# Layer 1 of a two-layer graph network on one core: value products in two bursts, small steps on GpSimd, a chained minimum

## The chip, the core and the metric

One core of a Trainium2 chip runs the whole program. The time is that of the device, in microseconds; smaller is better. Engines: TensorE (PE in the rows, PEld its weight loads), VectorE (DVE), ScalarE (ACT), GpSimd (POOL), and SyncE (SP), which issues the DMAs here.

## The reference, cut to what matters

x is (8, 2048, 128) in float32, adj (8, 2048, 2048). Layer 0 is a graph attention with four kinds of edge. Layer 1, which the change touches, is a masked attention with four heads of 32 columns, whose mask is that of the first graph:

```python
mask = jnp.where(adj[0] == 0, -1e9, 0.0)
qkv = x @ in_proj_w.T + in_proj_b
q, k, v = heads(q), heads(k), heads(v)            # 4 heads of 32
scores = einsum('bhnd,bhmd->bhnm', q, k) / sqrt(32) + mask
attn = softmax(scores, axis=-1)
out = einsum('bhnm,bhmd->bhnd', attn, v)
out = out.transpose(0, 2, 1, 3).reshape(B, N, E) @ out_w.T + out_b
x = layernorm(x + out)
```

## The kernel before, in words

Layer 0 runs first and leaves in DRAM the projected queries and keys (kept_stacks), the values and x (kept_x1v) and layer 1's mask in bfloat16 (kept_mask1). Layer 1 (layer1, L857) goes over TILES = 128 tiles of 128 rows, 16 for each of 8 batches. One step handles one tile, and in it four heads; each engine has its own instruction stream, in the order written out by hand in its step, and the streams meet in semaphores alone. Almost all steps run in a hardware loop over two tiles at a time (p is the parity of the tile).

The stages of a head h of tile i:

- score (L1043), TensorE: q against keys into scores in PSUM, in two halves of 1024 columns. Scores run two heads ahead of the turns, so in head 2 of tile i those of head 0 of tile i + 1 are computed.
- masked (L1184), VectorE: for each half, t = scores + mask, with the half's maximum into part_max; then negate (L1196) makes neg_max of the two maxima. It goes two heads ahead as well.
- probabilities (L1140), ScalarE: t = exp(t + neg_max) over 2048 columns in place, with the row sums into row_sum, one head ahead of the turns.
- turn (L1056), TensorE: the 16 blocks of 128x128 of t are transposed, in four groups of four, into blocks in PSUM. blocks has room for two groups, so the turns of group g wait until the copy of group g - 2 is done, and those of groups 0 and 1 for copies 2 and 3 of the head before.
- copy_blocks, ScalarE (L1147) and VectorE (L1201): each group from blocks to pt. COPIES (L911) is "ADAA" for each head: VectorE copies group 1, ScalarE the groups 0, 2 and 3. ScalarE's order in a head is: copy of group 0, exponential of the next head, copies of groups 2 and 3.
- values (L1072), TensorE: the products of v with the turned probabilities pt of the tile before, i - 1, all four heads side by side in 32-column strips of av. It is cut in four groups over the columns m; group h stands at the end of head h.

Around these, once a tile: the row sums of tile i - 1 are inverted and widened to 128 columns (invert, L1214, VectorE, in head 0), turned by TensorE behind the turns of head 0 (turn_wide, L1088), copied to inv_t by ScalarE in head 1; av is divided (divide, L1206, VectorE, head 0 of the next tile); project (L1096) multiplies by w_out at the end of head 1; VectorE adds res (add_residual, L1222, head 2), takes the moments (L1228, L1232, heads 2 and 3) and adds epsilon (L1236). GpSimd takes the root by a power (root, L1028), VectorE normalizes at the end of head 3 (finish_norm, L1246), and SP stores the tile. GpSimd also makes res = x1 + b_out (residual, L1022). Its order is residual(i), root(i - 2), and VectorE waits in finish_norm(i - 2) for that root.

SP's order in a step (L974): store of tile i - 3, the four loads of the next queries, in the last tile of a batch each followed by the keys of the next batch for that head, then x1, then the mask of tile i + 2.

## Time and profile before

| | us |
|---|---|
| median of 3 runs | 3492.84 (3488.04 to 3495.16) |
| the profiled execution's span | 3489.9 |
| TensorE busy | 3346.2 |
| ScalarE busy | 2902.0 |
| VectorE busy | 2692.1 |
| GpSimd busy | 645.9 |

Busy shares are means over both layers; layer 1 fills the last three fifths of the span. To read what a tile of layer 1 waits for, take the timeline of one tile, which repeats almost to the nanosecond, and look in brackets for the idle time of an engine ahead of an instruction and for what ended it. A line in the timeline merges neighbours of one kind: x8 are eight weight loads.

### The profile page before, as it was taken

The numbers are of one execution on the slowest core, as the hardware profiler recorded it, in microseconds if no ns is written. First come the engines' busy times: TensorE is split into PE (matmuls) and PEld (weight loads), VectorE is DVE, ScalarE is ACT, GpSimd is POOL, SyncE is SP. The second block draws the span as 40 slices with busy tenths as digits, with TensorE's granted clock in tenths as the row PEclk, the third lists the DMA queues.
The fourth block names the chain that finished last, engine by engine and source line by source line (L and its number), as shares of the span: only waits on it lengthen the run. The fifth ranks groups of instructions, "written<-read, shape, count | busy, mean of one in ns | idle before, by whom it ended". The sixth has DMA issues, their size and how long they took to land.

```text
span 3489.9 us, 111341 instructions
## 1 busy us (share of the span) xinstructions
PE 3346.2 (96%) x36119; PEld 2787.2 (80%) x36246; DVE 2692.1 (77%) x6181; ACT 2902.0 (83%) x4108; POOL 645.9 (19%) x1419
## 2 busy tenths in 40 slices
PE   6999999999999997999999999999999999999999
PEld 5788888888888886788788788787787787887887
DVE  5766666666666664888888888888888888888887
ACT  5777877787778785899899899899898898898997
POOL 2433333333334343000000000000000000000000
PEclk9999999999999998999999999999999999999999
DMA  6877777777677765313213213213213213213211
GB/s 212 256 229 224 221 231 209 234 214 231 199 241 205 243 201 151 93 52 77 77 52 80 74 57 80 68 57 81 67 57 85 64 56 85 64 55 87 69 50 37
DMA packets 506579, 447.28 MB, mean 128 GB/s; under 512 B 52849, under 2 KB 462961, under 8 KB 490097
## 3 DMA queue, kind: packets, MB, share of 16 engines
q1 hardware_dynamic: 506480, 446.25, 44.2%
q8 instruction: 27, 0.44, 0.1%
q14 instruction: 72, 0.58, 0.1%
HBM read 325.72 MB, written 120.32 MB: 128 GB/s over the span
## 4 chain that ended last, share of the span: by engine, by line
PE 56%; issue 3%; DMA 0%; DVE 0%; SPq 0%; ACT 0%; POOL 0%; DVEq 0%; POOLq 0%
PE l_blocks_ L1068 27%; PE l_av_ L1084 15%; PE l_scores_ L1052 13%; PE l_misc_ L1099 2%; PE l_misc_ L1093 0%; DMA l_keys_<-kept_stacks 0%; DVE l_pt_ L1203 0%; POOL l_rstd_ L1030 0%; SPq L937 0%; ACT l_t_ L1144 0%; DMA l_q_<-kept_stacks 0%; ACT l_pt_ L1149 0%; DVE l_z_ L1225 0%; SPq L944 0%; DVE l_t_ L1192 0%
## 5 line engine op out<-in xcount | busy, mean ns | idle before, releaser
L1192 DVE CUSTOM_DVE_ANT_0 l_t_<-l_scores_,l_mask_ 128x1024 f32<-128x1024 f32 x1024 | 1221.6, 1213 | 42.9 <-DMA l_mask_<-kept_mask 20.1
L1068 PE MATMUL l_blocks_<-c_ident,l_t_ 128*128 128x128 f32 x8192 | 1177.5, 276 | 33.8 <-DVE l_pt_ L1203 31.8
L1068 PEld LDWEIGHTS l_blocks_<-c_ident,l_t_ 128*128 128x128 f32 x8192 | 923.5, 141 | 297.0 <-ACT l_pt_ L1149 176.5
L1149 ACT ACTIVATE l_pt_<-l_blocks_ 128x512 f32<-128x512 f32 x1536 | 855.2, 591 | 231.7 <-PE l_blocks_ L1068 231.6
L1144 ACT ACTIVATE l_t_<-l_t_,l_neg_max_ 128x2048 f32<-128x2048 f32 x512 | 1023.7, 1999 | 23.9 <-DVE l_neg_max_ L1198 23.7
L1052 PE MATMUL l_scores_<-l_keys_,l_q_ 96*128 96x512 f32 x2048 | 735.1, 440 | 25.6 <-DMA l_keys_<-kept_stacks 23.3
L1084 PE MATMUL l_av_<-l_pt_,l_v_ 128*32 128x128 f32 x16384 | 558.8, 278 | 0.0
L515 PE MATMUL l_av_<-l_xv_,l_pt_ 128*128 128x128 f32 x4096 | 533.0, 278 | 0.7 <-DVE l_pt_ L748 0.7
L1203 DVE COPY l_pt_<-l_blocks_ 128x512 f32<-128x512 f32 x512 | 354.0, 691 | 192.3 <-PE l_blocks_ L1068 191.0
L515 PEld LDWEIGHTS l_av_<-l_xv_,l_pt_ 128*128 128x128 f32 x4096 | 487.1, 192 | 12.0 <-DVE l_pt_ L748 0.9
L1084 PEld LDWEIGHTS l_av_<-l_pt_,l_v_ 128*32 128x32 f32 x16384 | 420.2, 110 | 87.3 <-issue 86.5
L474 PE MATMUL l_scores_<-l_xt_,l_q_ 128*128 128x512 f32 x1536 | 423.9, 412 | 4.5 <-issue 3.0
L728 DVE CUSTOM_DVE_ANT_0 l_t_<-l_scores_,l_t_ 128x1024 f32<-128x1024 f32 x256 | 313.2, 1224 | 108.7 <-ACT l_t_ L612 108.5
L612 ACT ACTIVATE l_t_<-l_scores_ 128x1024 f32<-128x1024 f32 x256 | 262.5, 1025 | 128.5 <-PE l_scores_ L480 128.4
L1052 PEld LDWEIGHTS l_scores_<-l_keys_,l_q_ 96*128 96x128 f32 x2048 | 310.8, 192 | 29.8 <-issue 27.1
L617 ACT ACTIVATE l_pt_<-l_blocks_ 128x512 f32<-128x512 f32 x384 | 215.7, 598 | 133.8 <-PE l_blocks_ L492 133.6
L1026 POOL TENSOR_TENSOR l_res_<-l_x_,c_b_out 128x128 f32<-128x128 f32 x128 | 58.8, 460 | 1443.6 <-DVE l_z_ L1225 1178.9
L474 PEld LDWEIGHTS l_scores_<-l_xt_,l_q_ 128*128 128x128 f32 x1536 | 274.1, 192 | 51.1 <-issue 5.6
L492 PE MATMUL l_blocks_<-c_ident,l_t_ 128*128 128x128 f32 x2048 | 289.8, 275 | 0.0
L624 ACT ACTIVATE l_t_<-l_t_,l_neg_max_ 128x2048 f32<-128x2048 f32 x128 | 256.4, 2003 | 28.6 <-DVE l_neg_max_ L743 28.6
L634 ACT ACTIVATE l_junk_<-l_adj_,c_minus 128x2048 bf16<-128x2048 int32 x128 | 255.5, 1996 | 0.1
L492 PEld LDWEIGHTS l_blocks_<-c_ident,l_t_ 128*128 128x128 f32 x2048 | 237.2, 142 | 17.1 <-issue 0.2
(82 smaller groups left out, 2613.6 us busy)
## 6 DMA issues: line engine op xcount, KB each, us to landing
l_adj_<-adj SPq DMA_DIRECT2D x128, 1024.0 KB, 6.0
l_mask_<-kept_mask SPq DMA_DIRECT2D x128, 512.0 KB, 3.5
kept_stacks<-l_qk_ SPq DMA_DIRECT2D x384, 128.0 KB, 5.1
kept_xt<-l_prep_ SPq DMA_DIRECT2D x127, 256.0 KB, 6.1
l_q_<-kept_stacks SPq DMA_DIRECT2D x1536, 16.0 KB, 1.6
l_keys_<-kept_stacks SPq DMA_DIRECT2D x96, 256.0 KB, 5.4
l_q_<-kept_xt SPq DMA_DIRECT2D x128, 128.0 KB, 4.3
kept_x1v<-l_x1v_ SPq DMA_DIRECT2D x128, 128.0 KB, 5.4
```

Source lines behind the costliest of these rows:

```text
L474: nc.tensor.matmul(scores[:, at:at + BANK], q[p][:, q_part, :], xt[buf][:, x_part, at:at + BANK], start=(s == 0), stop=False)
L492: last = nc.tensor.transpose(blocks[:, (g % 2) * BANK + k * P:(g % 2) * BANK + (k + 1) * P], t[p][:, m * P:(m + 1) * P], c["ident"][:])
L515: last = nc.tensor.matmul(av[:, 0:D], pt[:, m, :], xv[buf][:, m, :], start=(m == 0), stop=(m == NT - 1))
L612: nc.scalar.activation(dst[:, h * HALF:(h + 1) * HALF], scores[:, h * HALF:(h + 1) * HALF], ACT.Relu, scale=1.0 / LEAKY - 1.0).then_inc(sl ...
L728: nc.vector.tensor_tensor_reduce(out=dst[:, cols], in0=scores[:, cols], in1=dst[:, cols], scale=LEAKY, scalar=-3.0e38, op0=ALU.add, op1=AL ...
L1052: last = nc.tensor.matmul(scores[:, at:at + BANK], q[:, h, :], keys[:, h, at:at + BANK], start=True, stop=True)
L1068: last = nc.tensor.transpose(blocks[:, (g % 2) * BANK + k * P:(g % 2) * BANK + (k + 1) * P], t[:, h, m * P:(m + 1) * P], c["ident"][:])
L1084: last = nc.tensor.matmul(av[lanes, 0:P], v[:, m, lanes], pt[p][:, h, m, :], start=(m == 0), stop=(m == NT - 1))
L1144: nc.scalar.activation(t[:, h, :], t[:, h, :], ACT.Exp, bias=neg_max[:, h:h + 1], accum_out=row_sum[p][:, h:h + 1]).then_inc(prob_done, 1)
L1149: nc.scalar.activation(pt[p][:, h, g * BLOCKS:(g + 1) * BLOCKS, :].rearrange("p m n -> p (m n)"), blocks[:, (g % 2) * BANK:(g % 2 + 1) * B ...
L1192: nc.vector.tensor_tensor_reduce(out=t[:, h, cols], in0=scores[:, cols], in1=mask[p][:, cols], scale=1.0, scalar=-3.0e38, op0=ALU.add, op1 ...
L1203: nc.vector.tensor_copy(pt[p][:, h, g * BLOCKS:(g + 1) * BLOCKS, :].rearrange("p m n -> p (m n)"), blocks[:, (g % 2) * BANK:(g % 2 + 1) * ...
```

## The change

Five edits, all in layer 1. (1) In the TensorE stream the value products of groups 0 and 1 stand together at the end of head 1, those of groups 2 and 3 at the end of head 3; heads 0 and 2 have none. (2) COPIES becomes "ADAD" for head 2: VectorE copies group 3 there, between the two masked halves. (3) masked writes the negative, t = -(scores + mask), and takes minima; the second half starts from the minimum of the first (part_min) and leaves the minimum over both in neg_max, so negate goes; the exponential gets scale = -1, and waits for part_done in place of neg_max_done. (4) The reciprocal of the row sums (as a power of -1), their widening, the epsilon and the normalization go from VectorE to GpSimd, whose order is now: widen(i - 1), norm(i - 2), residual(i). (5) With them go VectorE's waits on rstd_done and prob_done; add_residual now waits for the norm of the tile before, which still reads z.

```diff
@@ -79,7 +79,7 @@
     c = dict(
         ident=sb("ident", [P, P]), a=sb("a", [D, KINDS]), w_qkv=sb("w_qkv", [D, 3 * D]), w_out=sb("w_out", [D, D]),
         b_qk=sb("b_qk", [D, 2]), b_q=sb("b_q", [D, 1]), b_v=sb("b_v", [P, D]), b_out=sb("b_out", [P, D]),
-        half=sb("half", [P, 1]), minus1=sb("minus1", [P, 1]), high=sb("high", [P, 1]), ones=sb("ones", [P, 1]),
+        half=sb("half", [P, 1]), minus1=sb("minus1", [P, 1]), inverse=sb("inverse", [P, HEADS]), high=sb("high", [P, 1]), ones=sb("ones", [P, 1]),
         general=sb("general", [1, 1], I32),
     )
     loaded = hold.enter_context(nc.semaphore("loaded"))
@@ -105,6 +105,7 @@
             pool.memset(c["ident"][:], 0.0).then_inc(made, 1)
             pool.memset(c["half"][:], -0.5)
             pool.memset(c["minus1"][:], -1.0)
+            pool.memset(c["inverse"][:], -1.0)
             pool.memset(c["high"][:], 0.0)
             pool.memset(c["ones"][:], 1.0)
             pool.wait_ge(made, 1)
@@ -874,7 +875,7 @@
         v = sb("v", [P, NT, D])
         mask = pair(sb, "mask", [P, N], BF16)
         t = sb("t", [P, HEADS, N])
-        part_max = sb("part_max", [P, HEADS, 2])
+        part_min = sb("part_min", [P, HEADS])
         neg_max = sb("neg_max", [P, HEADS])
         row_sum = pair(sb, "row_sum", [P, HEADS])
         pt = pair(sb, "pt", [P, HEADS, NT, P])
@@ -900,7 +901,7 @@
         keys_loaded = [sem(f"keys_loaded{h}") for h in range(HEADS)]
         v_loaded = [sem(f"v_loaded{g}") for g in range(GROUPS)]
         mask_loaded, x1_loaded, out_stored = pair(sem, "mask_loaded"), pair(sem, "x1_loaded"), pair(sem, "out_stored")
-        scored, part_done, neg_max_done, prob_done = (sem(s) for s in ("scored", "part_done", "neg_max_done", "prob_done"))
+        scored, part_done, prob_done = (sem(s) for s in ("scored", "part_done", "prob_done"))
         turned, pt_act, pt_dve, av_done = (sem(s) for s in ("turned", "pt_act", "pt_dve", "av_done"))
         inv_done, wide_done, wide_turned, inv_t_done, o_done = (sem(s) for s in (
             "inv_done", "wide_done", "wide_turned", "inv_t_done", "o_done"))
@@ -908,7 +909,7 @@
             "projected", "res_done", "z_done", "stats_done", "mv_done", "eps_done", "rstd_done", "normed_done"))
 
 
-        COPIES = ("ADAA",) * HEADS
+        COPIES = ("ADAA", "ADAA", "ADAD", "ADAA")
         LAG = 3
 
         def copied(i, h, g):
@@ -1019,24 +1020,59 @@
 
             @block.gpsimd
             def _(pool):
+                spares = [pool.alloc_register(f"l1_spare{k}") for k in range(2)]
+
+                def ahead(*values):
+
+                    for spare, value in zip(spares, values):
+                        if not static(value):
+                            pool.reg_mov(spare, pool.to_reg(value))
+                    return [value if static(value) else spare for spare, value in zip(spares, values)]
+
                 def residual(i, p, n):
                     pool.wait_ge(x1_loaded[p], 16 * n)
                     if not (static(i) and i < 2):
                         pool.wait_ge(z_done, i - 1)
                     nc.gpsimd.tensor_tensor(res[p][:], x1[p][:], c["b_out"][:], ALU.add).then_inc(res_done, 1)
 
-                def root(i):
+                def widen(i, p):
+                    pool.wait_ge(prob_done, i * HEADS + HEADS)
+                    nc.gpsimd.tensor_tensor(inv_sum[:], row_sum[p][:], c["inverse"][:], ALU.pow).then_inc(inv_done, 1)
+                    inverted, read = ahead(i + 1, i)
+                    pool.wait_ge(c["made"], 2)
+                    pool.wait_ge(inv_done, inverted)
+                    if not (static(i) and i == 0):
+                        pool.wait_ge(wide_turned, read)
+                    nc.gpsimd.tensor_copy(inv_wide[:], inv_sum[:].unsqueeze(2).broadcast_to([P, HEADS, HD])).then_inc(wide_done, 1)
+
+                def norm(i, p, n):
+                    wait_apart(pool, c, mv_done, i + 1)
+                    nc.gpsimd.tensor_scalar(var_eps[:], mean_var[:, 1:2], EPS, None, ALU.add).then_inc(eps_done, 1)
                     pool.wait_ge(eps_done, i + 1)
                     nc.gpsimd.tensor_tensor(rstd[:], var_eps[:], c["half"][:], ALU.pow).then_inc(rstd_done, 1)
-
-                residual(0, 0, 1)
-                residual(1, 1, 1)
-                with pool.Fori(1, TILES // 2) as g:
+                    rooted, stored = ahead(i + 1, 16 * (n - 1))
+                    pool.wait_ge(c["made"], 2)
+                    pool.wait_ge(rstd_done, rooted)
+                    if not (static(i) and i < 2):
+                        pool.wait_ge(out_stored[p], stored)
+                    nc.gpsimd.tensor_scalar(normed[p][:], z[:], mean_var[:, 0:1], rstd[:], ALU.subtract,
+                                            ALU.mult).then_inc(normed_done, 1)
+
+                def step(i, p, n):
+                    if not (static(i) and i == 0):
+                        widen(i - 1, 1 - p)
+                    if not (static(i) and i < 2):
+                        norm(i - 2, p, n - 1)
+                    residual(i, p, n)
+
+                for i in range(4):
+                    step(i, i % 2, i // 2 + 1)
+                with pool.Fori(2, TILES // 2) as g:
                     for p in range(2):
-                        residual(g * 2 + p, p, g + 1)
-                        root(g * 2 + (p - 2))
-                root(TILES - 2)
-                root(TILES - 1)
+                        step(g * 2 + p, p, g + 1)
+                widen(TILES - 1, 1)
+                norm(TILES - 2, 0, TILES // 2)
+                norm(TILES - 1, 1, TILES // 2)
 
             @block.tensor
             def _(pe):
@@ -1113,7 +1149,8 @@
                         turn(i, h, 3)
                         if h == 0 and not (static(i) and i == 0):
                             turn_wide(i - 1)
-                        if not (static(i) and i == 0):
+                        if h % 2 and not (static(i) and i == 0):
+                            values(i - 1, 1 - p, h - 1)
                             values(i - 1, 1 - p, h)
                         if h == 1 and not (static(i) and i < 2):
                             project(i - 2)
@@ -1138,10 +1175,10 @@
             @block.scalar
             def _(act):
                 def probabilities(i, p, h):
-                    act.wait_ge(neg_max_done, i * HEADS + (h + 1))
+                    act.wait_ge(part_done, i * (2 * HEADS) + (2 * h + 2))
                     if h == 0 and not (static(i) and i < 2):
                         act.wait_ge(inv_done, i - 1)
-                    nc.scalar.activation(t[:, h, :], t[:, h, :], ACT.Exp, bias=neg_max[:, h:h + 1],
+                    nc.scalar.activation(t[:, h, :], t[:, h, :], ACT.Exp, bias=neg_max[:, h:h + 1], scale=-1.0,
                                          accum_out=row_sum[p][:, h:h + 1]).then_inc(prob_done, 1)
 
                 def copy_blocks(i, p, h, g):
@@ -1188,15 +1225,13 @@
                     if half == 0 and not (static(i) and i == 0):
                         dve.wait_ge(turned, i * (HEADS * GROUPS) + ((h + 1) * GROUPS - HEADS * GROUPS))
                     wait_apart(dve, c, scored, i * (2 * HEADS) + (2 * h + half + 1))
+                    if half == 1:
+                        dve.wait_ge(part_done, i * (2 * HEADS) + (2 * h + 1))
                     cols = slice(half * HALF, (half + 1) * HALF)
                     nc.vector.tensor_tensor_reduce(
-                        out=t[:, h, cols], in0=scores[:, cols], in1=mask[p][:, cols], scale=1.0, scalar=-3.0e38,
-                        op0=ALU.add, op1=ALU.max, accum_out=part_max[:, h, half:half + 1]).then_inc(part_done, 1)
-
-                def negate(i, h):
-                    dve.wait_ge(part_done, i * (2 * HEADS) + (2 * h + 2))
-                    nc.vector.tensor_scalar(neg_max[:, h:h + 1], part_max[:, h, 0:1], part_max[:, h, 1:2], -1.0,
-                                            ALU.max, ALU.mult).then_inc(neg_max_done, 1)
+                        out=t[:, h, cols], in0=scores[:, cols], in1=mask[p][:, cols], scale=-1.0,
+                        scalar=part_min[:, h:h + 1] if half else 3.0e38, op0=ALU.add, op1=ALU.min,
+                        accum_out=(neg_max if half else part_min)[:, h:h + 1]).then_inc(part_done, 1)
 
                 def copy_blocks(i, p, h, g):
                     dve.wait_ge(turned, i * (HEADS * GROUPS) + (h * GROUPS + g + 1))
@@ -1211,17 +1246,11 @@
                         dve.wait_ge(projected, i)
                     nc.vector.tensor_tensor(o_t[:], av[:, 0:P], inv_t[:], ALU.mult).then_inc(o_done, 1)
 
-                def invert(i, p):
-                    dve.wait_ge(prob_done, i * HEADS + HEADS)
-                    nc.vector.reciprocal(inv_sum[:], row_sum[p][:]).then_inc(inv_done, 1)
-                    dve.wait_ge(inv_done, i + 1)
-                    if not (static(i) and i == 0):
-                        dve.wait_ge(wide_turned, i)
-                    nc.vector.tensor_copy(inv_wide[:], inv_sum[:].unsqueeze(2).broadcast_to([P, HEADS, HD])).then_inc(wide_done, 1)
-
                 def add_residual(i, p):
                     dve.wait_ge(projected, i + 1)
                     dve.wait_ge(res_done, i + 1)
+                    if not (static(i) and i == 0):
+                        dve.wait_ge(normed_done, i)
                     nc.vector.tensor_tensor(z[:], misc[:, P:2 * P], res[p][:], ALU.add).then_inc(z_done, 1)
 
 
@@ -1232,23 +1261,6 @@
                 def gather_moments(i):
                     wait_apart(dve, c, stats_done, i + 1)
                     nc.vector.bn_aggr(out=mean_var[:], in_=stats[:]).then_inc(mv_done, 1)
-
-                def add_eps(i):
-                    dve.wait_ge(mv_done, i + 1)
-                    nc.vector.tensor_scalar(var_eps[:], mean_var[:, 1:2], EPS, None, ALU.add).then_inc(eps_done, 1)
-
-                def norm(i, p):
-                    add_residual(i, p)
-                    moments(i)
-                    gather_moments(i)
-                    add_eps(i)
-
-                def finish_norm(i, p, n):
-                    dve.wait_ge(rstd_done, i + 1)
-                    if not (static(i) and i < 2):
-                        dve.wait_ge(out_stored[p], 16 * (n - 1))
-                    nc.vector.tensor_scalar(normed[p][:], z[:], mean_var[:, 0:1], rstd[:], ALU.subtract,
-                                            ALU.mult).then_inc(normed_done, 1)
 
                 def step(i, p, g):
                     for h in range(HEADS):
@@ -1258,8 +1270,6 @@
                         if h == 0:
                             if not (static(i) and i < 2):
                                 divide(i - 2)
-                            if not (static(i) and i == 0):
-                                invert(i - 1, 1 - p)
                         behind = not (static(i) and i < 2)
                         if behind and h == 2:
                             add_residual(i - 2, p)
@@ -1270,20 +1280,14 @@
                             masked(*ahead[:3], 0, ahead[3])
                         if behind and h == 2:
                             moments(i - 2)
-                        if behind and h == 3:
-                            add_eps(i - 2)
                         for k in mine[1:]:
                             copy_blocks(i, p, h, k)
                         if more:
                             masked(*ahead[:3], 1, ahead[3])
-                            negate(ahead[0], ahead[2])
-                        if behind and h == 3:
-                            finish_norm(i - 2, p, g)
 
                 for h in range(2):
                     for half in range(2):
                         masked(0, 0, h, half, 1)
-                    negate(0, h)
                 for i in range(4):
                     step(i, i % 2, i // 2)
                 with dve.Fori(2, TILES // 2 - 1) as g:
@@ -1291,13 +1295,11 @@
                         step(g * 2 + p, p, g)
                 step(TILES - 2, 0, TILES // 2 - 1)
                 step(TILES - 1, 1, TILES // 2 - 1)
-                divide(TILES - 2)
-                invert(TILES - 1, 1)
-                norm(TILES - 2, 0)
-                finish_norm(TILES - 2, 0, TILES // 2)
-                divide(TILES - 1)
-                norm(TILES - 1, 1)
-                finish_norm(TILES - 1, 1, TILES // 2)
+                for i in (TILES - 2, TILES - 1):
+                    divide(i)
+                    add_residual(i, i % 2)
+                    moments(i)
+                    gather_moments(i)
 
 
 def program(nc, io, out):
```

## Rows read from the trace of the kernel before

**Rows 1.** The page, busy time of each engine
```profile
PE 3346.2 (96%) x36119; PEld 2787.2 (80%) x36246; DVE 2692.1 (77%) x6181; ACT 2902.0 (83%) x4108; POOL 645.9 (19%) x1419
```

**Rows 2.** Timeline (start us, us, engine line), first weight loads of each head
```profile
2399.05 0.91 PEld L1068 LDWEIGHTS l_blocks_<-c_ident,l_t_ 128*128 128x128 f32 x8
2402.96 0.86 PEld L1068 LDWEIGHTS l_blocks_<-c_ident,l_t_ 128*128 128x128 f32 x8 [0.20 <-ACT l_pt_ L1149]
...
2406.83 0.86 PEld L1068 LDWEIGHTS l_blocks_<-c_ident,l_t_ 128*128 128x128 f32 x8 [0.20 <-ACT l_pt_ L1149]
...
2410.80 0.86 PEld L1068 LDWEIGHTS l_blocks_<-c_ident,l_t_ 128*128 128x128 f32 x8 [0.20 <-ACT l_pt_ L1149]
...
2414.87 0.91 PEld L1068 LDWEIGHTS l_blocks_<-c_ident,l_t_ 128*128 128x128 f32 x8
```

**Rows 3.** Timeline of head 3: ScalarE, and TensorE's value products
```profile
2403.66 0.60 ACT L1149 ACTIVATE l_pt_<-l_blocks_ 128x512 f32<-128x512 f32 x1 [0.31 <-PE l_blocks_ L1068]
2404.16 2.00 ACT L1144 ACTIVATE l_t_<-l_t_,l_neg_max_ 128x2048 f32<-128x2048 f32 x1
...
2405.82 0.81 PEld L1084 LDWEIGHTS l_av_<-l_pt_,l_v_ 128*32 128x32 f32 x32 [0.17 <-issue]
2406.14 1.08 ACT L1149 ACTIVATE l_pt_<-l_blocks_ 128x512 f32<-128x512 f32 x2
```

**Rows 4.** Timeline of the layer's first heads, without value products
```profile
1407.82 0.86 PEld L1068 LDWEIGHTS l_blocks_<-c_ident,l_t_ 128*128 128x128 f32 x8 [0.58 <-ACT l_t_ L1144]
...
1411.69 0.86 PEld L1068 LDWEIGHTS l_blocks_<-c_ident,l_t_ 128*128 128x128 f32 x8 [0.84 <-ACT l_t_ L1144]
```

**Rows 5.** Timeline: the projection's load in head 1; the layer's last products
```profile
2414.65 0.30 PEld L1099 LDWEIGHTS l_misc_<-c_w_out,l_o_t_ 128*128 128x128 f32 x2 [0.20 <-issue]
...
3478.26 3.43 PEld L1084 LDWEIGHTS l_av_<-l_pt_,l_v_ 128*32 128x32 f32 x128
```

**Rows 6.** Timeline of head 2 on VectorE
```profile
2400.24 0.69 DVE L1203 COPY l_pt_<-l_blocks_ 128x512 f32<-128x512 f32 x1 [0.90 <-PE l_blocks_ L1068]
...
2402.18 0.29 DVE L1230 BATCH_NORM_STATS2 l_stats_<-l_z_ 128x6 f32<-128x128 f32 x1
2402.39 1.21 DVE L1192 CUSTOM_DVE_ANT_0 l_t_<-l_scores_,l_mask_ 128x1024 f32<-128x1024 f32 x1
```

**Rows 7.** Groups by line, 1950 to 2425 us (busy, mean ns, idle before)
```profile
L1198 DVE TENSOR_SCALAR l_neg_max_<-l_part_max_ 128x1 f32<-128x1 f32 x118 | 25.2, 214 | 4.2
L1030 POOL TENSOR_TENSOR l_rstd_<-l_var_eps_,c_half 128x1 f32<-128x1 f32 x30 | 16.5, 551 | 128.8 <-DVE l_var_eps_ L1238 128.8
L1026 POOL TENSOR_TENSOR l_res_<-l_x_,c_b_out 128x128 f32<-128x128 f32 x30 | 13.8, 460 | 323.5 <-DVE l_z_ L1225 281.3 <-DMA l_x_<-kept_x1v 42.1
```

**Rows 8.** Timeline around the first batch boundary
```profile
1643.23 0.34 SPq L972 DMA_DIRECT2D out<-l_normed_  x1
...
1656.87 1.08 SPq L968 DMA_DIRECT2D l_x_<-kept_x1v  x1
...
1658.48 0.86 PEld L1068 LDWEIGHTS l_blocks_<-c_ident,l_t_ 128*128 128x128 f32 x8 [0.20 <-issue]
...
1663.27 0.45 POOL L1026 TENSOR_TENSOR l_res_<-l_x_,c_b_out 128x128 f32<-128x128 f32 x1 [21.08 <-DMA l_x_<-kept_x1v]
...
1664.27 0.35 DVE L1250 TENSOR_SCALAR l_normed_<-l_z_,l_mean_var_,l_rstd_ 128x128 f32<-128x128 f32 x1 [5.24 <-POOL l_rstd_ L1030]
...
1665.52 0.71 PEld L1068 LDWEIGHTS l_blocks_<-c_ident,l_t_ 128*128 128x128 f32 x4 [5.00 <-DVE l_pt_ L1203]
...
1668.64 0.89 PEld L1068 LDWEIGHTS l_blocks_<-c_ident,l_t_ 128*128 128x128 f32 x8 [0.38 <-issue]
```

**Rows 9.** Stretches: length, busy time by engine, granted clock, DMA share, GB/s
```profile
1412.00:1414.00 2.00, 0.79 (x8) 0.54 (x6) 1.17 (x4) 1.68 (x3) 0.00 (x0) 1.00 0.46 108
1416.00:1417.00 1.00, 1.00 (x8) 0.97 (x7) 1.00 (x3) 0.49 (x2) 0.00 (x0) 0.58 0.14 33
1666.00:1668.00 2.00, 2.00 (x28) 1.59 (x31) 1.86 (x4) 0.77 (x2) 0.00 (x0) 0.50 0.09 25
```

## The prediction

> **What bounds the kernel now.** I read the busy times first. TensorE is busy 96% of the span, ScalarE 83%, VectorE 77%, GpSimd 19% [rows 1]. That looks like a kernel bound by TensorE, in which two things should pay: fewer switches between kinds of matmul, and less work for the other engines. Busy shares don't say which wait ends last, so I went on to the timeline of one tile of layer 1, the only layer that the change touches (the turns of its second head start at 1407.82 [rows 4], so it fills some 2,080 us of the span).
>
> I take as the start of a head the first weight load of its turns (L1068). One tile has starts at 2399.05 (head 2), 2402.96 (head 3), 2406.83 (head 0), 2410.80 (head 1) and 2414.87 (head 2 again) [rows 2]. The heads therefore take 3.91, 3.87, 3.97 and 4.07 us, the tile 15.82 us. Three of the four starts show 0.20 us of idle weight loading that ends with ScalarE's copy into pt, not with anything of TensorE's own.
>
> Inside head 3 [rows 3]: its value products start 2.86 us after the head's start, behind a pause of 0.17, and load for 0.81; after 0.20 more the next head starts. That is TensorE's sum: 2.86 + 0.81 + 0.20 = 3.87. ScalarE has a sum of its own over the same head: copy of group 0 at +0.70, the exponential at +1.20, the copies of groups 2 and 3 at +3.18, and the next head's turns at +3.87, 0.69 behind the start of the copy of group 2. The reason is in the code: the turns of group 0 of the next head write the half of blocks that group 2 is copied from, that copy stands behind the exponential of 2 us on ScalarE, and the exponential stands behind the copy of group 0, which waits for the turns of group 0. So there is a ring, turns 0, copy 0, exponential, copy 2, turns 0 of the next head, and it takes as long as TensorE's own work. The two bounds tie in heads 2 and 3.
>
> What a head would take with no value products in it is shown at the layer's start, where the first tile has none: the starts are 1407.82 and 1411.69, again 3.87 us apart, and TensorE's weight loads pause 0.84 us ahead of the second, waiting for ScalarE [rows 4]. The ring alone is worth 3.87 us.
>
> **The change, part by part.**
>
> *Two bursts.* Heads 0 and 2 lose their value products, heads 1 and 3 do those of two groups. In head 2 the products go and the ring stays: 3.91 as before. Head 0 took 3.97 since the turn of inv_wide (L1093) came on top of its products; without them it hides in the pause, and the head takes the ring's 3.87: -0.10. In heads 1 and 3 TensorE carries a second group. Its size is in the last burst of the layer, where four groups run without a break: 3.43 us of weight loads for 128 products [rows 5], so (3.43 - 0.81) / 3 = 0.87 for each group after the first, with no new pause. Head 3 has no slack for it (TensorE ended with the ring): 3.87 + 0.87 = 4.74. Head 1 was TensorE's already, with the projection's load behind its products [rows 5]: 4.07 + 0.87 = 4.94. Nothing takes this back in the following head. ScalarE is idle while the burst runs, but its next exponential stands behind a copy that needs the turns behind the burst. The tile: 3.87 + 4.94 + 3.91 + 4.74 = 17.46 us, 1.64 more than 15.82. 127 tiles have such bursts behind another tile's turns: 127 x 1.64 = +208 us.
>
> *5 of 16 copies on VectorE.* Group 3 of head 2 moves from ScalarE to VectorE. Copy 3 is not in the ring, so ScalarE only gets a longer pause. On VectorE the copy (0.69, the row of its other copy) goes in ahead of the second masked half, which now starts at 2402.39 behind the statistics [rows 6]. It would start 0.6 to 0.7 later and end near 2404.3; with its accumulator read the exponential of head 3 could start near 2404.4 in place of 2404.16 [rows 3]. It is 0.25 late, in head 3, where the ring has got 0.87 of slack from the burst: nothing. Without that cover it would cost 127 x 0.25 = 32 us.
>
> *Negated max.* One small operation of 0.21 [rows 7] goes from VectorE between the second half and the exponential. The second half now waits for the accumulator of the first; the two stood back to back. The trace has no add-min and no such wait; I bound both by zero and by the 0.21 that goes, and take zero net: VectorE waits 0.90 us ahead of its copy in head 2 [rows 6] and is in no case last.
>
> *GpSimd.* VectorE loses the norm (0.35, [rows 8]), the reciprocal, the widening and the epsilon. As it wasn't last in a head, that brings nothing in the steady tile. On GpSimd the queue becomes, from the moment the moments are gathered in head 3: epsilon, power, norm, residual, power, widening. VectorE's copy of head 3 starts about 1.2 behind the head's start (2400.24 against 2399.05 in head 2), so the moments are there near +2.2. The rows for GpSimd are 0.46 for 128x128 with two inputs and 0.55 for a power of 128x1 [rows 7]; six operations of at most 0.55 and six hand-overs of some 0.1 make 3.9, so inv_wide is ready at +6.1, 1.4 into head 0 (head 3 being 4.74 long). It is wanted behind turn 3, at 2.86 - 0.17 = 2.7, and TensorE then has another 3.87 - 2.7 - 0.3 = 0.9 of pause. The chain may take 2.2 us longer before it costs anything; I take zero. The bounds are zero and, at twice the rows' durations (+3.3), 1.1 a tile, 140 us; I take the lower as the operations are those of the rows.
>
> The Trainium skill says in its GPSIMD Engine Reference, section Engine selection, that two-input elementwise work is about twice as slow there as on VectorE. With the norm at twice VectorE's 0.35 the chain grows by an estimated 0.2 us, which stays within the slack; the only pair here, 0.46 for the addition, bears no more than that.
>
> *Batch boundaries.* There the present kernel loses something that the change takes away. SP issues the keys of the next batch ahead of x1; at the first boundary the store of an output row goes out at 1643.23, the x1 load at 1656.87, the residual runs at 1663.27, and only then GpSimd gets to the power of an older tile. VectorE waits 5.24 us for it with the norm at 1664.27, and TensorE, starved of VectorE's copy, 5.00 [rows 8]. Head 0 there takes 1668.64 - 1658.48 = 10.16 us in place of 3.97: 6.2 lost, at seven boundaries 43 us. In the new order VectorE waits for no norm, and GpSimd's norm stands ahead of the residual that waits for x1. What comes behind it now is the widening, so the new question is when x1 arrives. SP's queue takes 20.0 us from the store to the residual. The store was released about 0.6 behind the last tile's start (1658.48 - 15.82 = 1642.66); now at head 3's start + 3.8, thus 0.9 ahead of it. Residual done: -0.9 + 20.0 + 0.5 = 19.6, in a tile that takes 17.46, so 2.1 into the next; power, widening and hand-overs: 3.4. The turn of inv_wide is wanted at 2.7 and can be had until some 3.6. It just fits; I leave 0.3 a boundary: -5.9 x 7 = -41 us.
>
> *Ends.* One more memset, and at the end a widening one or two operations later, against a VectorE that no longer waits for the power between the last two tiles: zero, 3 us either way.
>
> **Sum.** +208 - 41 = +167 on the profiled 3489.9 us: 3657. The median of the runs is 2.9 above the profiled execution, so 3660 us, 4.8% slower.
>
> **Rivals.**
> (a) *The other way: faster.* If TensorE's own sum were the only bound, a head without products would lose 0.17 + 0.81 + 0.20 = 1.18 and a head with two groups gain 0.87: -0.31 a pair, -0.62 a tile, -79 us, with the boundaries' 43: 3371. It decides where the two heads without products take under 3.2 us each (2 x 0.66 covers 1.64 less the 0.33 a tile that the boundaries bring). For it speaks 96% of busy time; against it the 3.87 with a pause of 0.84 [rows 4]. 6 in 100, and 3 in 100 for a half-way case near no change.
> (b) *A wait in the place of the one removed at the boundaries.* x1 comes late enough that TensorE waits at the turn of inv_wide. Each microsecond costs 7; at the full 6.2 it is 3702. For it: my sum fits by 0.2 us only. Against: the wait on VectorE is gone in any case. 15 in 100.
> (c) *The clock.* At the layer's start the granted clock stays 1.00 through the head behind a pause of 0.84 and in 1412 to 1414, where TensorE was busy 0.79 of 2 us, and is 0.58 in 1416 to 1417; behind the boundary's stop it is 0.50, the lower level of 1.2 GHz [rows 9]. The new heads 0 and 2 pause about 0.9 to 1.2 us. If the clock fell once in each tile and met a burst of 1.68, that would double: +1.7 x 127 = 213, so 3873. The pause of 0.84 that was survived speaks against it, the longer pause and its repetition for it. 7 in 100. The Trainium skill, in TensorE: Matmul & The Clock Gate, section A second HAM failure mode: psum-queue depth-cycling, says that frequent short idles between groups of matmuls can make the clock oscillate; by that rule this rival would be the likely one, and the trace agrees with it only as far as 1416 to 1417.
>
> **How the numbers follow.** My forecast 69 in 100, at 3630 to 3690 (second group at 0.81 to 0.90: 3643 to 3668; VectorE's 0.25 uncovered: 3692), (a) 9, (b) 15, (c) 7. The range takes the forecast and (b): 3625 to 3710. Faster by over 0.2% 6 in 100, within 0.2% 3, slower 91; 0.2%, 7 us, is about what a measurement of this kernel can tell from none.
>
> **What would show it.** Right: starts of heads 3.87, 4.94, 3.91, 4.74 apart; ahead of heads 1 and 3 a pause of TensorE of 0.9 to 1.2 us that ends with ScalarE; ScalarE idle about 1.2 ahead of copy 0 behind each burst; VectorE's 5 us wait at the boundaries gone, and head 0 there at 3.9 to 4.3. Wrong: heads 0 or 2 under 3.8 (the ring isn't one); a second group well off 0.87; a clock of 0.50 in the steady tile; TensorE waiting for l_inv_wide_.

## The result and the profile after

| | median us | runs | profiled span |
|---|---|---|---|
| before | 3490.44 | 3487.12 to 3495.16 (4) | 3489.9 |
| after | 3676.24 | 3667.39 to 3676.90 (4) | 3674.4 |

The ratio is 1.0525, with a 95% interval of 1.0506 to 1.0544: 5.3% slower. The forecast was 3660 us, in a range of 3625 to 3710.

The page of the kernel after, first the line of busy times, which answers to [rows 1], then the granted clock in 40 slices:

```profile
span 3674.4 us, 111879 instructions
...
PE 3327.9 (91%) x36119; PEld 2807.7 (76%) x36246; DVE 2623.9 (71%) x5285; ACT 2852.9 (78%) x3980; POOL 939.8 (26%) x1932
...
PEclk9999999999999998999999999999999999999999
```

TensorE's busy share has fallen from 96% to 91% in a longer span. The clock is at nine tenths or more in all but one slice. So TensorE waits more and doesn't run slower.

The timeline of weight loads over one tile (start, duration, instruction, idle before it and what ended it), which answers to [rows 2]:

```profile
2402.49 0.85 PEld L1104 LDWEIGHTS l_blocks_<-c_ident,l_t_ 128*128 128x128 f32 x8 [1.14 <-ACT l_pt_ L1186]
...
2405.33 1.69 PEld L1120 LDWEIGHTS l_av_<-l_pt_,l_v_ 128*32 128x32 f32 x64 [0.17 <-issue]
2407.21 0.85 PEld L1104 LDWEIGHTS l_blocks_<-c_ident,l_t_ 128*128 128x128 f32 x8 [0.20 <-issue]
...
2408.55 0.42 PEld L1104 LDWEIGHTS l_blocks_<-c_ident,l_t_ 128*128 128x128 f32 x4 [0.22 <-ACT l_pt_ L1186]
...
2409.85 0.14 PEld L1129 LDWEIGHTS l_misc_<-c_ident,l_inv_wide_ 128*128 128x128 f32 x1
2411.02 0.91 PEld L1104 LDWEIGHTS l_blocks_<-c_ident,l_t_ 128*128 128x128 f32 x8 [1.03 <-ACT l_pt_ L1186]
...
2413.92 1.69 PEld L1120 LDWEIGHTS l_av_<-l_pt_,l_v_ 128*32 128x32 f32 x64 [0.17 <-issue]
...
2416.02 0.91 PEld L1104 LDWEIGHTS l_blocks_<-c_ident,l_t_ 128*128 128x128 f32 x8
...
2419.89 0.86 PEld L1104 LDWEIGHTS l_blocks_<-c_ident,l_t_ 128*128 128x128 f32 x8 [1.14 <-ACT l_pt_ L1186]
```

The turns are L1104 now, the value products L1120, the turn of inv_wide L1129. Heads start at 2402.49 (head 3), 2407.21 (0), 2411.02 (1), 2416.02 (2) and 2419.89 (3): 4.72, 3.81, 5.00, 3.87, a tile of 17.40 us for 15.82. The heads without products take what they took with them, and they do it with a pause of 1.03 or 1.14 us that ends with ScalarE's copy. A burst of two groups loads for 1.69, without a pause inside it.

Windows of the same trace: length, busy time of each engine, granted clock, DMA share, GB/s. The first is a steady tile, the second lies behind a boundary's stop:

```profile
2402.00:2420.00 18.00, 15.82 (x212) 13.18 (x213) 14.17 (x28) 14.44 (x21) 3.31 (x6) 1.00 0.17 47
...
2817.00:2819.00 2.00, 2.00 (x10) 1.91 (x9) 0.18 (x1) 1.32 (x3) 0.00 (x0) 0.50 0.16 45
```

GpSimd in the steady tile; the groups of before are in [rows 7]:

```profile
2404.69 0.23 POOL L1050 TENSOR_SCALAR l_var_eps_<-l_mean_var_ 128x1 f32<-128x1 f32 x1 [13.71 <-DVE l_mean_var_ L1263]
2405.00 0.58 POOL L1052 TENSOR_TENSOR l_rstd_<-l_var_eps_,c_half 128x1 f32<-128x1 f32 x1
2405.75 0.81 POOL L1058 TENSOR_SCALAR l_normed_<-l_z_,l_mean_var_,l_rstd_ 128x128 f32<-128x128 f32 x1 [0.17 <-POOL l_rstd_ L1052]
2406.52 0.46 POOL L1036 TENSOR_TENSOR l_res_<-l_x_,c_b_out 128x128 f32<-128x128 f32 x1
2406.93 1.03 POOL L1040 TENSOR_TENSOR l_inv_sum_<-l_row_sum_,c_inverse 128x4 f32<-128x4 f32 x1
2408.08 0.29 POOL L1046 COPY l_inv_wide_<-l_inv_sum_ 128x128 f32<-128x128 f32 x1
```

The chain (epsilon, power, norm, residual, power, widening) takes 3.68 us from 2404.69 to 2408.37. TensorE turns inv_wide at 2409.85, 1.48 us later: the chain is covered.

The same chain at a batch boundary, here the fifth, on GpSimd:

```profile
2809.19 0.81 POOL L1058 TENSOR_SCALAR l_normed_<-l_z_,l_mean_var_,l_rstd_ 128x128 f32<-128x128 f32 x1 [0.17 <-POOL l_rstd_ L1052]
2814.62 0.46 POOL L1036 TENSOR_TENSOR l_res_<-l_x_,c_b_out 128x128 f32<-128x128 f32 x1 [4.62 <-DMA l_x_<-kept_x1v]
2815.03 1.03 POOL L1040 TENSOR_TENSOR l_inv_sum_<-l_row_sum_,c_inverse 128x4 f32<-128x4 f32 x1
2816.18 0.29 POOL L1046 COPY l_inv_wide_<-l_inv_sum_ 128x128 f32<-128x128 f32 x1
```

and TensorE's weight loads there:

```profile
2810.66 0.85 PEld L1104 LDWEIGHTS l_blocks_<-c_ident,l_t_ 128*128 128x128 f32 x8 [0.20 <-issue]
...
2816.59 0.18 PEld L1129 LDWEIGHTS l_misc_<-c_ident,l_inv_wide_ 128*128 128x128 f32 x1 [3.26 <-issue]
2816.80 1.58 PEld L1104 LDWEIGHTS l_blocks_<-c_ident,l_t_ 128*128 128x128 f32 x8
```

The store that opens SyncE's last step of that batch, and TensorE's first weight load of head 0 of that batch's last tile:

```profile
2792.77 0.36 SPq L973 DMA_DIRECT2D out<-l_normed_  x1
```

```profile
2793.27 0.85 PEld L1104 LDWEIGHTS l_blocks_<-c_ident,l_t_ 128*128 128x128 f32 x8 [0.20 <-issue]
```

The residual waits 4.62 us for x1, and behind it stand the power and the widening that TensorE needs. Its turn of inv_wide comes 3.26 us late, and the next turns load for 1.58 instead of 0.9 us, at a clock of 0.50 (the row of 2817 to 2819 above). The head takes 6.14 us.

**The account.** A tile I measure between two successive weight loads of the turn of inv_wide. The steady tile went from 15.81 to 17.39: 127 x 1.58 = +201. What the two tiles at a boundary take over two steady ones, I call its excess: 48.5 us over all seven before, 26.8 after: -22. The layer's first turn of inv_wide comes at 1427.8 in place of 1423.8: +4; the end, behind the last, grew by 0.6. In sum +184; the spans differ by 184.5; the rest is in the layer's first and last tiles.

### The profile page after: what moved, and what is told of

The parts are those of the page before. It is cut to its first block and busy times, and to the rows that moved or that the text cites. A ratio compares the mean times of both kernels' runs of the same rounds, so it can differ in the third digit from the quotient of the medians.

```text
span 3674.4 us, 111879 instructions
## 1 busy us (share of the span) xinstructions
PE 3327.9 (91%) x36119; PEld 2807.7 (76%) x36246; DVE 2623.9 (71%) x5285; ACT 2852.9 (78%) x3980; POOL 939.8 (26%) x1932
## 5 line engine op out<-in xcount | busy, mean ns | idle before, releaser
L1104 PE MATMUL l_blocks_<-c_ident,l_t_ 128*128 128x128 f32 x8192 | 1183.8, 277 | 212.0 <-ACT l_pt_ L1186 212.0
L1104 PEld LDWEIGHTS l_blocks_<-c_ident,l_t_ 128*128 128x128 f32 x8192 | 930.7, 142 | 481.5 <-ACT l_pt_ L1186 362.1
L1186 ACT ACTIVATE l_pt_<-l_blocks_ 128x512 f32<-128x512 f32 x1408 | 792.6, 591 | 437.2 <-PE l_blocks_ L1104 426.3
L1238 DVE COPY l_pt_<-l_blocks_ 128x512 f32<-128x512 f32 x640 | 439.7, 687 | 444.8 <-PE l_blocks_ L1104 444.8
L1231 DVE CUSTOM_DVE_ANT_0 l_t_<-l_scores_,l_mask_,l_part_min_ 128x1024 f32<-128x1024 f32 x512 | 656.1, 1281 | 68.5 <-DVE l_part_min_ L1231 66.2
L1231 DVE CUSTOM_DVE_ANT_0 l_t_<-l_scores_,l_mask_ 128x1024 f32<-128x1024 f32 x512 | 619.1, 1209 | 29.1 <-DMA l_mask_<-kept_mask 19.8
L1120 PE MATMUL l_av_<-l_pt_,l_v_ 128*32 128x128 f32 x16384 | 501.6, 275 | 0.0
L1050 POOL TENSOR_SCALAR l_var_eps_<-l_mean_var_ 128x1 f32<-128x1 f32 x128 | 29.4, 230 | 1735.7 <-DVE l_mean_var_ L1263 1735.7
L1120 PEld LDWEIGHTS l_av_<-l_pt_,l_v_ 128*32 128x32 f32 x16384 | 433.0, 110 | 43.7 <-issue 43.4
L1088 PEld LDWEIGHTS l_scores_<-l_keys_,l_q_ 96*128 96x128 f32 x2048 | 312.6, 193 | 29.8 <-issue 26.8
L618 ACT ACTIVATE l_pt_<-l_blocks_ 128x512 f32<-128x512 f32 x384 | 215.6, 599 | 135.8 <-PE l_blocks_ L493 135.8
```

The source lines that it names most:

```text
L1088: last = nc.tensor.matmul(scores[:, at:at + BANK], q[:, h, :], keys[:, h, at:at + BANK], start=True, stop=True)
L1104: last = nc.tensor.transpose(blocks[:, (g % 2) * BANK + k * P:(g % 2) * BANK + (k + 1) * P], t[:, h, m * P:(m + 1) * P], c["ident"][:])
L1120: last = nc.tensor.matmul(av[lanes, 0:P], v[:, m, lanes], pt[p][:, h, m, :], start=(m == 0), stop=(m == NT - 1))
L1186: nc.scalar.activation(pt[p][:, h, g * BLOCKS:(g + 1) * BLOCKS, :].rearrange("p m n -> p (m n)"), blocks[:, (g % 2) * BANK:(g % 2 + 1) * B ...
L1231: nc.vector.tensor_tensor_reduce(out=t[:, h, cols], in0=scores[:, cols], in1=mask[p][:, cols], scale=-1.0, scalar=part_min[:, h:h + 1] if ...
L1238: nc.vector.tensor_copy(pt[p][:, h, g * BLOCKS:(g + 1) * BLOCKS, :].rearrange("p m n -> p (m n)"), blocks[:, (g % 2) * BANK:(g % 2 + 1) * ...
```

## The experiments

Three questions: is it the bursts alone, is the ring the reason, and what rules the boundaries? The rivals to the ring were TensorE's own work and, for the boundary, VectorE's wait for the power against the arrival of x1. The table has the steady tile and the summed excess of the seven boundaries, read as above, from one profiled execution of each. A ratio is against the kernel before as it was timed beside that run. e5, e6 and e9 leave out half of the exponentials, so they tell of time alone.

| run | median us | ratio, 95% interval | tile | excess |
|---|---|---|---|---|
| before | 3490.44 | | 15.81 | 48.5 |
| after | 3676.24 | 1.0525 (1.0506 to 1.0544) | 17.39 | 26.8 |
| e1, after with four bursts | 3516.64 | 1.0080 (1.0049 to 1.0111) | 15.95 | 52.5 |
| e2, before with two bursts | 3670.95 | 1.0505 (1.0470 to 1.0539) | 17.45 | 22.0 |
| e7, after, copy on ScalarE | 3676.01 | 1.0531 (1.0510 to 1.0552) | 17.44 | 22.2 |
| e3, after, x1 first | 3648.84 | 1.0443 (1.0408 to 1.0478) | 17.39 | 3.0 |
| e4, before, x1 first | 3461.50 | 0.9901 (0.9869 to 0.9934) | 15.81 | 18.9 |
| e8, e1 + e7 + e3 | 3474.66 | 0.9955 (0.9939 to 0.9972) | 15.80 | 25.7 |
| e13, e4, SyncE written out | 3444.47 | 0.9874 (0.9854 to 0.9895) | 15.80 | 5.1 |
| e5, before, half exponential | 3486.55 | 0.9991 (0.9971 to 1.0011) | 15.79 | 50.5 |
| e6, after, half exponential | 3569.43 | 1.0226 (1.0205 to 1.0246) | 16.46 | 43.5 |
| e9, e6 + e7 | 3517.50 | 1.0074 (1.0045 to 1.0103) | 16.04 | 42.2 |
| e10, split exponential | 3722.21 | 1.0651 (1.0623 to 1.0680) | 17.98 | 0.3 |
| e12, e10 with four bursts | 3523.36 | 1.0087 (1.0059 to 1.0114) | 16.24 | 18.4 |

**The bursts, undone and alone.** Undone in the kernel after; the same edit backwards makes e2 of the kernel before:

```diff
-if h % 2 and not (static(i) and i == 0):
-    values(i - 1, 1 - p, h - 1)
+if not (static(i) and i == 0):
     values(i - 1, 1 - p, h)
```

> The changed kernel with its value products back in four bursts, one at the end of each head; all else as changed. Theory: the tile of the changed kernel takes 17.40 us because the ring of ScalarE (turns 0, copy 0, exponential, copy 2) keeps a head without products at 3.8 to 3.9 us while a head with two groups takes 0.87 more. With four bursts the tile is 15.8 to 16.0 (VectorE's copy in head 2 makes the next exponential up to 0.2 late, now without cover), the boundaries keep their gain of some 21 us and the layer's start its loss of 4: 3470 to 3500 us. Rival, the copy on VectorE or the steps on GpSimd carry much of the loss: over 3560.

> The kernel before with the two bursts alone. Theory: 1.58 to 1.64 us more in each of 127 tiles, boundaries as before: 3690 to 3700 us, some 20 slower than the changed kernel. Rival, the other edits carry part of the loss: under 3640.

The bursts carry the loss: alone they make the tile 17.45, undone it is 15.95. Both medians missed what I expected, e1 by 17 us above, e2 by 19 below, and both through the boundaries. In e1 the excess is 52.5, more than before. Its first boundary, in TensorE's weight loads, and then one head of the steady tile:

```profile
1666.32 0.18 PEld L1129 LDWEIGHTS l_misc_<-c_ident,l_inv_wide_ 128*128 128x128 f32 x1 [4.42 <-issue]
...
1668.60 1.57 PEld L1104 LDWEIGHTS l_blocks_<-c_ident,l_t_ 128*128 128x128 f32 x8 [0.38 <-issue]
...
2414.86 0.91 PEld L1104 LDWEIGHTS l_blocks_<-c_ident,l_t_ 128*128 128x128 f32 x8 [0.32 <-ACT l_pt_ L1185]
```

The wait for the norm on VectorE (5.24 in [rows 8]) is gone, and TensorE waits 4.42 at the turn of inv_wide instead. In e2, with the old order, VectorE waits less than it did:

```profile
1682.92 0.34 DVE L1251 TENSOR_SCALAR l_normed_<-l_z_,l_mean_var_,l_rstd_ 128x128 f32<-128x128 f32 x1 [3.55 <-POOL l_rstd_ L1030]
```

3.55 and not 5.24 us. So the bursts alone bring the boundaries from 48.5 to 22.0, and GpSimd's new order brings nothing at either length of tile: 52.5 for 48.5 with four bursts, and with two 22.2 (e7, below) for 22.0. That it is the longer tile by which the bursts do it, since x1 has 1.6 us more to come, is argued from the 1.7 by which the wait shrank.

The last row of e1 has 0.32 in the place of 0.20: the copy that moved to VectorE shows, once the burst doesn't cover it. It costs 15.95 - 15.80 (e8) = 0.15 a tile.

**The copy back on ScalarE, in the kernel after.**

```diff
-COPIES = ("ADAA", "ADAA", "ADAD", "ADAA")
+COPIES = ("ADAA",) * HEADS
```

> The changed kernel with all copies of group 3 back on ScalarE. Theory: neither copy 3 on ScalarE nor its place on VectorE is in the ring or last anywhere under the cover of the bursts: tile 17.39 within 0.05, 3670 to 3685 us. Rival, relieving ScalarE of the copy brings something: over 3690.

17.44 for 17.39: under the bursts the copy on VectorE saves 0.05 us a tile, 6 us in all. The median is the same, as the excess of the boundaries is 22.2 without that copy and 26.8 with it, and the layer's first turn of inv_wide came 4.8 sooner.

**The exponential halved**, in the kernels before and after. ScalarE then goes over 1024 of the 2048 columns, and with scale 0 the scores don't enter; the other columns stay as they are. That takes 0.9 us out of the ring and nothing from TensorE:

```diff
-nc.scalar.activation(t[:, h, :], t[:, h, :], ACT.Exp, bias=neg_max[:, h:h + 1],
+nc.scalar.activation(t[:, h, 0:HALF], t[:, h, 0:HALF], ACT.Exp, bias=neg_max[:, h:h + 1], scale=0.0,
```

> The kernel before with ScalarE's exponential over 1024 of the 2048 columns and without the scores in it (scale 0): it leaves out half of the exponentials and the scores' part of the rest, and nothing else of the work; it takes some 1.0 us off the ring turns 0, copy 0, exponential, copy 2. Theory: in the kernel before TensorE's own sum ties with the ring in each head, so a shorter ring alone brings nearly nothing: tile 15.6 to 15.8, 3465 to 3490 us. Rival, ScalarE is the bound: up to 4 x 1.0 a tile less, under 3100 us.

> The changed kernel with the same half exponential (half of the exponentials and the scores in the rest left out). Theory: here the ring alone holds heads 0 and 2, so they fall from 3.8 to some 2.9, where TensorE's sum for a head without products takes over; tile 15.2 to 15.9 in place of 17.39, 3400 to 3500 us, and two bursts are then no slower than four. Rival, no ring (the burst costs for another reason, such as VectorE or GpSimd): 3676 within 20.

In e5 the tile stays at 15.79, and the releaser changes. Weight loads, starts of three heads:

```profile
2401.28 0.86 PEld L1068 LDWEIGHTS l_blocks_<-c_ident,l_t_ 128*128 128x128 f32 x8 [0.20 <-issue]
...
2405.24 0.86 PEld L1068 LDWEIGHTS l_blocks_<-c_ident,l_t_ 128*128 128x128 f32 x8 [0.20 <-issue]
...
2409.31 0.91 PEld L1068 LDWEIGHTS l_blocks_<-c_ident,l_t_ 128*128 128x128 f32 x8
```

"issue" stands where ScalarE's copy stood in [rows 2]: the ring is out of it, and TensorE's own sum binds at the same length. In e6 the ring's relief shows at once, but the tile is 16.46 and the median 3569, where I expected 15.2 to 15.9 and at most 3500:

```profile
2400.74 0.91 PEld L1104 LDWEIGHTS l_blocks_<-c_ident,l_t_ 128*128 128x128 f32 x8
...
2403.75 0.42 PEld L1104 LDWEIGHTS l_blocks_<-c_ident,l_t_ 128*128 128x128 f32 x4 [0.28 <-ACT l_pt_ L1186]
2404.80 0.42 PEld L1104 LDWEIGHTS l_blocks_<-c_ident,l_t_ 128*128 128x128 f32 x4 [0.63 <-DVE l_pt_ L1238]
...
2409.10 0.85 PEld L1104 LDWEIGHTS l_blocks_<-c_ident,l_t_ 128*128 128x128 f32 x8 [0.20 <-issue]
...
2412.06 0.42 PEld L1104 LDWEIGHTS l_blocks_<-c_ident,l_t_ 128*128 128x128 f32 x4 [0.18 <-ACT l_pt_ L1186]
```

The heads without products take 3.01 (2400.74 to 2403.75) and 2.96 (2409.10 to 2412.06) for 3.87 and 3.81. The head at 2403.75 takes 5.35, though: its second turns wait for VectorE's second copy, and its exponential waits too, here on ScalarE:

```profile
2405.99 1.15 ACT L1181 ACTIVATE l_t_<-l_t_,l_neg_max_ 128x1024 f32<-128x1024 f32 x1 [0.94 <-DVE l_neg_max_ L1231]
```

VectorE, slack in the kernel after, is last here. With that copy on ScalarE:

> As e6 (two bursts; half of the exponentials and the scores in the rest left out), with the copies of group 3 back on ScalarE. In e6 heads 0 and 2 fell to 2.96 and 3.01 us, but head 3 took 5.35 since TensorE waited for VectorE's second copy, and the tile stayed at 16.46. Theory: without that copy head 3 comes back towards 4.8 and the tile to 15.5 to 16.0, under or near the 15.79 of the kernel before with the same half exponential: 3420 to 3500 us. Rival, VectorE is too long for a head of 3 us in any case: tile over 16.2, over 3540.

The tile falls to 16.04, near the upper end of 15.5 to 16.0 but outside it; the median is 17 us above its range, as the boundaries took 42 us again. Some 1.4 of the 1.6 us that two bursts lose are thus the ring's. Even then two bursts don't beat e5's 15.79; what holds the last 0.25 stays open.

**The load of x1 ahead of queries and keys**, in the kernels after (e3) and before (e4):

```diff
+load_x1(i, p)
 for h in range(HEADS):
     ...
-load_x1(i, p)
```

> The changed kernel with SP's load of x1 moved ahead of the loads of queries and keys in each step. Theory: at a boundary TensorE waits some 3 us at the turn of inv_wide for a chain that begins with the late x1, and its clock falls behind that; a batch takes 4.0 us over 16 x 17.40. With x1 early this goes: 7 x 4.0 = 28 us less, 3648 us, and no wait for l_inv_wide_. Rival, the boundary waits for the keys or for SP in another way: the same 3676 within 5.

> The kernel before with the same move of the x1 load. Theory: the 5 us wait of VectorE for the root goes, with TensorE's stop and its cold clock behind it: 7 x 6.2 = 43 us less, 3447 us. Rival, the stop at the boundary is the keys' or another transfer's: no change.

e3 came at what I expected, and a boundary costs 0.4 us in the mean: what was left there in the kernel after was the wait for x1. e4 gained 29 us, 14 less than I expected. SyncE's queue at its second boundary, with the mask's load and the next store:

```profile
1911.62 0.93 SPq L950 DMA_DIRECT2D l_mask_<-kept_mask  x1
1920.11 0.37 SPq L972 DMA_DIRECT2D out<-l_normed_  x1
```

VectorE had the norm of the stored tile at

```profile
1913.38 0.34 DVE L1250 TENSOR_SCALAR l_normed_<-l_z_,l_mean_var_,l_rstd_ 128x128 f32<-128x128 f32 x1
```

so the store goes out 6.4 us after the norm's end. The queries of the next tile come behind it, and TensorE waits for them:

```profile
1921.09 0.91 PEld L1068 LDWEIGHTS l_blocks_<-c_ident,l_t_ 128*128 128x128 f32 x8
1924.22 0.30 PEld L1052 LDWEIGHTS l_scores_<-l_keys_,l_q_ 96*128 96x128 f32 x2 [2.22 <-issue]
```

The row names no releaser; the three loads of the queries of head 0 went out from 1921.41 on, and the last of them landed at 1923.96. At the first and the last boundary the store goes out 0.20 and 0.02 us after the norm, and the excess is 0.4 and 1.5; at the five between the store is 5.9 to 6.5 late and the excess 2.6 to 4.9. Those five are where SyncE's loop over batches jumps back, and the trace has the jump itself: the compare-and-branch of L1012 ends at 1912.71, and SyncE's next instruction starts at 1919.86, 7.15 us later; at the other four it is 6.8 to 7.2.

**SyncE's loop written out**, on e4:

```diff
-with sp.Fori(1, B - 1) as b:
+for b in range(1, B - 1):
     graph(b)
```

> The kernel before with the load of x1 first, and SyncE's loop over batches written out for each batch (no jump back). In the run with the x1 load first alone (3461.5 us), the excess of a boundary over two steady tiles is 0.4 and 1.5 us at the first and the last boundary and 2.6 to 4.9 at the five between; SyncE's store there goes out 6 to 7 us after the norm at the five and 0.2 us after it at the first and the last. The five are those at which SyncE's loop over batches jumps back. Theory (the jump back costs SyncE some 6 us, instructions being loaded at those places): the excess falls to 0.4 to 1.5 at all seven, in sum to 3 to 10 from 18.9, and the median to 3446 to 3454. Rival (the transfers of keys, values and queries that meet there hold SyncE's queue): the excess stays near 18.9 and the median at 3458 to 3464. Half-way: code that is written out is loaded as well, once for each batch, and costs the same 6 us: then the median stays too, but the first and last boundaries speak against it.

The store of the same tile at that boundary, and its norm on VectorE:

```profile
1911.31 0.36 SPq L972 DMA_DIRECT2D out<-l_normed_  x1
```

```profile
1910.95 0.34 DVE L1250 TENSOR_SCALAR l_normed_<-l_z_,l_mean_var_,l_rstd_ 128x128 f32<-128x128 f32 x1
```

It goes out within 0.03 us of the norm's end. The excess is 5.1 in sum, the median 3444.47 (1.5 below the range that I gave; the layer's first turn of inv_wide also came 1.8 earlier). The jump back costs SyncE the 6 us; that they are spent on fetching instructions wasn't shown. The loads and stores that the program asks for are the same in both. This is the fastest version, 1.3% under the kernel before.

**The other parts without the bursts (e8)**, four bursts, the copy on ScalarE, x1 first, the rest of the change kept:

> Four bursts, all copies of group 3 on ScalarE, x1 loaded first; GpSimd's steps and the chained minimum as changed. Theory: tile 15.8, since the 0.14 of the four-burst kernel over 15.81 was VectorE's second copy alone, and the boundaries keep 0.5 to 3 us each: 3440 to 3465 us. Rival, the chained minimum or GpSimd's slower steps carry those 0.14: tile 15.95, over 3470.

The tile is 15.80, as expected: chained minimum, GpSimd's norm, power and widening cost nothing in the steady tile, and bring nothing. The median missed the range by 10 us above: the boundaries cost 0.9 to 5.7 us each, where I expected 0.5 to 3, and most at the five with the jump (3.9 to 5.7). e8 is 13 us slower than e4, of which 7 stand at the boundaries; what in the kept edits costs them wasn't tested.

**A shorter ring with whole work.** The exponential in two halves, the copy of group 2 between them, groups 0 and 1 turned behind the first half; group 3 of two heads on VectorE, x1 first, and the two row sums added on GpSimd. ScalarE's order, cut to its core:

```diff
+probabilities(*ahead, 0)
 copy_blocks(i, p, h, mine[1])
+probabilities(*ahead, 1)
```

> The whole computation with a shorter ring: two bursts, x1 first, each exponential in two halves of 1024 columns with copy 2 between them, so that the ring is turns 0, copy 0, half an exponential, copy 2; the two row sums are added on GpSimd; VectorE copies group 3 in heads 1 and 3. Theory: the ring is some 3.0 us; ScalarE, VectorE and TensorE then have 14.8, 14.8 and 15.4 us of work a tile, and the tile takes 15.4 to 16.0: 3420 to 3500 us, against 3649 for the same kernel with whole exponentials. Rival, the rest of what the bursts cost isn't the ring's: over 3600.

> e10 with four bursts. Theory: TensorE's own sum of 15.8 binds in each head, so the shorter ring is worth nothing here: tile 15.8 to 16.1, 3465 to 3510 us, no faster than e10. Rival, the split itself costs: over 3520.

Both missed, e10 by 222 us and e12 by 13. Weight loads of e10:

```profile
2402.75 0.91 PEld L1107 LDWEIGHTS l_blocks_<-c_ident,l_t_ 128*128 128x128 f32 x8
...
2405.76 0.42 PEld L1107 LDWEIGHTS l_blocks_<-c_ident,l_t_ 128*128 128x128 f32 x4 [0.29 <-ACT l_pt_ L1191]
2407.38 0.42 PEld L1107 LDWEIGHTS l_blocks_<-c_ident,l_t_ 128*128 128x128 f32 x4 [1.20 <-ACT l_pt_ L1191]
...
2411.66 0.85 PEld L1107 LDWEIGHTS l_blocks_<-c_ident,l_t_ 128*128 128x128 f32 x8 [0.20 <-issue]
```

and ScalarE there:

```profile
2405.12 0.59 ACT L1191 ACTIVATE l_pt_<-l_blocks_ 128x512 f32<-128x512 f32 x1
2405.60 1.15 ACT L1186 ACTIVATE l_t_<-l_t_,l_neg_max_ 128x1024 f32<-128x1024 f32 x1
...
2406.73 1.08 ACT L1191 ACTIVATE l_pt_<-l_blocks_ 128x512 f32<-128x512 f32 x2
```

The head without products takes 3.01, as a short ring should give. The next takes 5.90, as its second turns wait 1.20 for a copy that now stands behind the second half of the exponential: the ring has moved one group on. The rival as worded, that what the bursts cost isn't the ring's, doesn't follow from the 3722: another ring took the place of the first. With four bursts (e12) the tile is 16.24 for e8's 15.80, and the median lies where the rival had it, that the split itself costs. VectorE's two more copies are in that difference as well, and the two weren't separated. The two bursts lose by 1.74 there. In no version here do they win.

## Why the prediction was right, and where it missed

**The ring.** Right. Heads of 3.81 and 3.87 without products, each with a pause that ends with ScalarE, answer to 3.87 and 3.91; e5, e6 and e9 show that it is the exponential's place in the ring that holds them. The row of the layer's start names the exponential and not the copy as what ended its pause, but ScalarE's order, and the 0.7 us from the start of the copy of group 2 to the turns, were those of the steady tile. Rival (a), TensorE's sum as the only bound, wanted under 3.2 a head; that is what a head takes once the ring is shorter (3.01, 2.96).

**The second group.** Priced at 0.87; head 3 took 4.72 for 4.74, head 1 5.00 for 4.94. The tile grew by 1.58 and not 1.64, 127 x 0.06 = 7 us less than I had: heads 0, 2 and 3 came 0.06, 0.04 and 0.02 shorter, head 1 0.06 longer.

**The boundaries.** This step failed: -22 and not -41. The sum took the 20.0 us from store to residual as a fixed length, and let it start earlier, at -0.9 from the last tile's start. At the fifth boundary the store went out at -0.50 (2792.77 against 2793.27), and it took 21.85 to the residual at 2814.62; over the seven boundaries it is 21.1 to 21.9 after, for 19.5 to 20.2 before. Counted from the last tile's start the residual began at +21.35, over the seven at +20.5 to +21.4, and in the kernel before at +20.5 to +21.3: the earlier store brought x1 no sooner. Loads between the store and x1 wait for scores of this same tile (load_q waits for scored), which would hold x1 to the tile and not to the store; that is argued from the code and not tested. Release and length put the widening some 2.3 us behind my sum, against a margin of 0.2. The operations on GpSimd did not: the power of 128x4 took 1.03 where I had at most 0.55, but residual and widening took less, and all three 1.85 for 1.8. That is rival (b) in part, with TensorE waiting 3.26. I gave it 15 in 100; a margin of 0.2 us deserved more.

The reason was wrong too. I credited the gain to the norm's removal from VectorE and to the order on GpSimd; e1, e2 and e7 show that these are worth nothing there, and that the two bursts bring it all.

**VectorE's copy.** The cover held in the steady tile. Priced at 0.25 a tile without it; 0.15 was measured. At the boundaries, where I priced nothing, the copy goes with 4.6 us more of excess (26.8 against e7's 22.2), by one trace of each.

**Negated max, GpSimd.** Zero net, by e8's tile. The chain was put at 3.9 us and took 3.68, with a norm of 0.81 where 0.70 was the estimate. That estimate put the norm under the wrong half of a rule: the Trainium skill (GPSIMD Engine Reference, Engine selection) has GpSimd about twice as slow for two-input work, and "roughly line-rate" for one input, and the norm reads one tensor and two values a partition. Measured, it took 0.81 against 0.35 on VectorE [rows 8], 2.3 times; here the measurement decides.

**The clock.** It stayed at 1.00 through 18 us with pauses of 1.03 to 1.14 us, so rival (c) is out. The oscillation that the Trainium skill (TensorE: Matmul & The Clock Gate, A second HAM failure mode: psum-queue depth-cycling) tells of for frequent short idles doesn't show in this stage.

**The ends.** Priced at zero, measured +4.6. The start varies between runs of the same tile (1427.8 in the kernel after, 1424.6 in e3), so no cause is named.

On the profiled execution the total was 17 us low: 19 from the boundaries and 5 from the ends, less 7 from the tile. The steady tile, which carries the loss, was foreseen by its mechanism; that the total came within 17 us and not 24 is owed to errors of opposite sign.

## What to carry to other kernels

Fewer, longer bursts pay only if the phases that they leave are bound by the engine that is relieved. Look in a phase that already lacks the work, as the layer's first tile did here, and read what ended its pauses: a ring of in-order engines over a shared buffer takes its own time, whatever the busy shares say. At the seams between loops look at the order in the DMA queue, and at what its issuing engine does there, first: two small edits at that place took 1.3% off, with the steady tile untouched.
